# Layer one of a graph attention stage: four block products with W1 from seven half products instead of eight

### Which function is being tuned?

```python
def _gat_layer(x, W, a_src, a_dst, b, src, dst, n_nodes):
    h = x @ W
    e_src = h @ a_src
    e_dst = h @ a_dst
    e = jax.nn.leaky_relu(e_src[src] + e_dst[dst], NEG_SLOPE)
    m = jax.ops.segment_max(e, dst, num_segments=n_nodes)
    w = jnp.exp(e - m[dst])
    z = jax.ops.segment_sum(w, dst, num_segments=n_nodes)
    alpha = w / z[dst]
    out = jax.ops.segment_sum(h[src] * alpha[:, None], dst, num_segments=n_nodes)
    return out + b
...
h = _gat_layer(xn, W1, att_src1, att_dst1, b1, src, dst, n_nodes)   # xn: 1250 x 768, W1: 768 x 768, float32
h = jax.nn.relu(h)
out = _gat_layer(h, W2, att_src2, att_dst2, b2, src, dst, n_nodes)
```

### Which lines change?

Blocks two to five of layer one no longer call `product_pe`. The block's `yb` is taken as a two by two matrix A (two tiles of 125 rows by two halves of the 768 inner columns), and W1 as a two by two matrix B of 384 x 384. Seven half products of sums of these blocks, three matmuls each, replace eight. VectorE forms the four sums of W1's blocks once, after the first block, the four sums of A's blocks for each of the four blocks, and adds up the parts that come out; ScalarE copies one part from PSUM to SBUF. The sums need room, so two of the three first inputs of `mix_tile`, the first addend and two bias rows are loaded after layer one's last product instead of before it. On VectorE, z of the next block and the scores of the block after that now follow the finished rows.

```diff
+            def use_seven(self, w, sums, parts):
+
+                self.B11, self.B12, self.B21, self.B22 = (w[:, 3 * r:3 * r + 3, c * HALF:(c + 1) * HALF] for r in range(2) for c in range(2))
+                self.T1, self.T2, self.T3, self.T4, self.S1, self.S2, self.S3 = sums
+                self.U2, self.U4 = parts
+                self.A11, self.A12, self.A21, self.A22 = (yb[:, 3 * r:3 * r + 3, u * R:(u + 1) * R] for u in range(2) for r in range(2))
+
+            def weight_sums_dve(self, dve):
+                nc.vector.tensor_tensor(self.T3, self.B22, self.B12, ALU.subtract).then_inc(self.t_ready, 1)
+                dve.wait_ge(self.t_ready, 1)
+                nc.vector.tensor_tensor(self.T1, self.B12, self.B11, ALU.subtract).then_inc(self.t_ready, 1)
+                dve.wait_ge(self.t_ready, 2)
+                nc.vector.tensor_tensor(self.T2, self.B22, self.T1, ALU.subtract).then_inc(self.t_ready, 1)
+                dve.wait_ge(self.t_ready, 3)
+                nc.vector.tensor_tensor(self.T4, self.B21, self.T2, ALU.subtract).then_inc(self.t_ready, 1)
+
+            def row_sums_dve(self, dve, b, i):
+                dve.wait_ge(self.y_rd, b * 3 + 3)
+                if b:
+                    dve.wait_ge(self.o_mm, b * 2)
+                nc.vector.tensor_tensor(self.S1, self.A21, self.A22, ALU.add).then_inc(self.s_ready, 1)
+                dve.wait_ge(self.s_ready, i * 4 + 1)
+                nc.vector.tensor_tensor(self.S2, self.S1, self.A11, ALU.subtract).then_inc(self.s_ready, 1)
+
+            def more_row_sums_dve(self, dve, i):
+                nc.vector.tensor_tensor(self.S3, self.A11, self.A21, ALU.subtract).then_inc(self.s_ready, 1)
+                dve.wait_ge(self.p_mm, i * 6 + 2)
+                nc.vector.tensor_tensor(self.S2, self.A12, self.S2, ALU.subtract).then_inc(self.s_ready, 1)
+
+            def copy_part_act(self, act, i):
+                act.wait_ge(self.p_mm, i * 6 + 1)
+                if i:
+                    act.wait_ge(self.u_ready, i * 5)
+                nc.scalar.activation(self.U2[:R], ps[:R, 4, 0:HALF], ACT.Copy).then_inc(self.p_c, 1)
+
+            def seven_pe(self, pe, b, i, among=None):
+
+                def product(bank, lhs, rhs, first, last):
+                    for k in range(3):
+                        done = nc.tensor.matmul(ps[:R, bank, 0:HALF], lhs[:, k, :], rhs[:, k, :], start=(first and k == 0), stop=(last and k == 2),
+                                                skip_group_check=True)
+                    return done
+
+                if b:
+                    pe.wait_ge(self.o_rd, b * 2)
+                pe.wait_ge(self.y_rd, b * 3 + 2)
+                product(4, self.A11, self.B11, True, False).then_inc(self.p_mm, 1)
+                pe.wait_ge(self.t_ready, 4)
+                pe.wait_ge(self.s_ready, i * 4 + 2)
+                product(5, self.S2, self.T2, True, True).then_inc(self.p_mm, 1)
+                pe.wait_ge(self.y_rd, b * 3 + 3)
+                pe.wait_ge(self.p_c, i + 1)
+                product(4, self.A12, self.B21, False, True).then_inc(self.p_mm, 1)
+                if among:
+                    among()
+                product(6, self.S1, self.T1, True, False).then_inc(self.p_mm, 1)
+                pe.wait_ge(self.s_ready, i * 4 + 3)
+                product(7, self.S3, self.T3, True, False).then_inc(self.p_mm, 1)
+                pe.wait_ge(self.s_ready, i * 4 + 4)
+                pe.wait_ge(self.u_ready, i * 5 + 2)
+                product(6, self.S2, self.B22, False, True).then_inc(self.p_mm, 1)
+                pe.wait_ge(self.u_ready, i * 5 + 3)
+                product(7, self.A22, self.T4, False, True).then_inc(self.o_mm, 2)
+
+            def second_part_dve(self, dve, i):
+                dve.wait_ge(self.p_c, i + 1)
+                dve.wait_ge(self.p_mm, i * 6 + 2)
+                nc.vector.tensor_tensor(self.U2[:R], ps[:R, 5, 0:HALF], self.U2[:R], ALU.add).then_inc(self.u_ready, 1)
+
+            def rows_of_seven_dve(self, dve, b, i, to, addend):
+
+                left, right = slice(0, HALF), slice(HALF, D)
+
+                def finish_half(u, cols, of):
+                    nc.vector.scalar_tensor_tensor(to[u][:R, cols], of, rz[:R, u:u + 1], addend(u)[:R, cols], ALU.mult, ALU.add).then_inc(self.o_rd, 1)
+
+                dve.wait_ge(self.z_rd, b + 1)
+                dve.wait_ge(self.p_mm, i * 6 + 3)
+                nc.vector.scalar_tensor_tensor(to[0][:R, left], ps[:R, 4, 0:HALF], rz[:R, 0:1], addend(0)[:R, left], ALU.mult, ALU.add).then_inc(self.h_rd, 1)
+                dve.wait_ge(self.u_ready, i * 5 + 1)
+                dve.wait_ge(self.p_mm, i * 6 + 4)
+                nc.vector.tensor_tensor(self.U4[:R], ps[:R, 6, 0:HALF], self.U2[:R], ALU.add).then_inc(self.u_ready, 1)
+                dve.wait_ge(self.u_ready, i * 5 + 2)
+                dve.wait_ge(self.p_mm, i * 6 + 5)
+                nc.vector.tensor_tensor(self.U4[:R], ps[:R, 7, 0:HALF], self.U4[:R], ALU.add).then_inc(self.u_ready, 1)
+                dve.wait_ge(self.u_ready, i * 5 + 3)
+                nc.vector.scalar_tensor_tensor(to[1][:R, right], self.U4[:R], rz[:R, 1:2], addend(1)[:R, right], ALU.mult, ALU.add).then_inc(self.h_rd, 1)
+                dve.wait_ge(self.h_rd, i * 2 + 2)
+                dve.wait_ge(self.p_mm, i * 6 + 6)
+                nc.vector.tensor_tensor(self.U4[:R], ps[:R, 6, 0:HALF], self.U2[:R], ALU.add).then_inc(self.u_ready, 1)
+                dve.wait_ge(self.u_ready, i * 5 + 4)
+                finish_half(0, right, self.U4[:R])
+                dve.wait_ge(self.o_mm, b * 2 + 2)
+                nc.vector.tensor_tensor(self.U2[:R], ps[:R, 7, 0:HALF], self.U2[:R], ALU.add).then_inc(self.u_ready, 1)
+                dve.wait_ge(self.u_ready, i * 5 + 5)
+                finish_half(1, left, self.U2[:R])
...
-        mTe = [cut(AT_XT + 2 * T * 2 * R + K * R * u, K, R) for u in range(3)]
+        AT_T = AT_XT + 2 * T * 2 * R
+        AT_Q = AT_A + K * D + 2 * K * R
+        SUM = 3 * HALF
+        mTe = [cut(AT_R + N * 4, K, R)] + [cut(AT_T + K * R * u, K, R) for u in range(2)]
+        seven_sums = ([W1_s[:, 0:3, HALF:D]] + [cut(at, 3, HALF) for at in (AT_T, AT_T + SUM, AT_Q)]
+                      + [cut(at, 3, R) for at in (AT_T + 2 * SUM, AT_T + 2 * SUM + 3 * R, AT_Q + SUM)])
         W2_s = cut(AT_S1, K, D)
-        xe = [cut(AT_R + N * 4, D)] + [cut(AT_WQ + D * u, D) for u in range(2)]
+        xe = [cut(AT_T + 2 * K * R, D)] + [cut(AT_WQ + D * u, D) for u in range(2)]
...
+        g1.use_seven(W1_s, seven_sums, [junk4[:, a * HALF:(a + 1) * HALF] for a in range(2)])
...
+                for g in range(3):
+                    sp.wait_ge(mT_st[g], 16 * MT_GROUP.count(g))
+                sp.dma_start(mTe[0], mT_d[0]).then_inc(mld[0], 16)
+                sp.wait_ge(g1.o_mm, 2 * B)
+                sp.dma_start(mTe[1], mT_d[1]).then_inc(mld[1], 16)
+                load_x(0)
                 sp.dma_start(bo_row, bo.partition_broadcast(P)).then_inc(bold, 16)
                 sp.dma_start(bb_row, b2.partition_broadcast(P)).then_inc(bold, 16)
-                load_x(0)
-                for g in range(3):
-                    sp.wait_ge(mT_st[g], 16 * MT_GROUP.count(g))
-                for u in range(3):
-                    sp.dma_start(mTe[u], mT_d[u]).then_inc(mld[u], 16)
-                sp.wait_ge(g1.o_mm, 2 * B)
-                for u in range(1, 3):
-                    load_x(u)
+                load_x(1)
+                sp.dma_start(mTe[2], mT_d[2]).then_inc(mld[2], 16)
+                load_x(2)
...
+                    else:
+                        act.wait_ge(esd4, 4 * b)
+                        g1.copy_part_act(act, b - 1)
...
-                def finish(b, u):
-                    if b:
-                        dve.wait_ge(x2_st[u], b * 16)
-                    else:
-                        dve.wait_ge(b1ld, 16)
-                        dve.wait_ge(v_ld, 32)
+                def finish(u):
                     nc.vector.scalar_tensor_tensor(halves(x2s[u][:R]), ps[:R, 4 + 2 * u:6 + 2 * u, 0:HALF], rz[:R, u:u + 1], halves(b1_row[:R]),
                                                    ALU.mult, ALU.add).then_inc(g1.o_rd, 1)
+
+                def next_es_ed(b, u):
                     dve.wait_ge(o_r, b * 2 + (u + 1))
                     for n in range(2):
                         if b or u or n:
@@ -1493,15 +1603,37 @@
 
                 g1.z_dve(dve, 0)
                 for b in range(B):
+                    if b:
+                        g1.row_sums_dve(dve, b, b - 1)
                     if b + 1 < B:
-                        g1.score_dve(dve, b + 1)
+                        if b == 0:
+                            g1.score_dve(dve, 1)
                         g1.att_dve(dve, b + 1)
+                    if b:
+                        g1.more_row_sums_dve(dve, b - 1)
                     g1.invert_dve(dve, b)
-                    if b + 1 < B:
```

(38 more changed lines are left out.)

### What did one profiled run look like?

The page is one execution under the profiler, slowest core; times in us unless marked ns, Lnnn a source line. Parts: engine busy times, 40 slices in busy tenths (PEclk is TensorE's granted clock), DMA queues, the critical chain, the costliest instruction groups (busy, mean ns, idle before and its releaser), DMA issues.

```text
span 976.2 us, 11159 instructions
## 1 busy us (share of the span) xinstructions
PE 942.1 (96%) x4314; PEld 661.5 (68%) x4314; DVE 537.6 (55%) x926; ACT 206.0 (21%) x346; POOL 67.9 (7%) x118
## 2 busy tenths in 40 slices
PE   7999999999799999999999999999999999999995
PEld 7565666666455576868778655586877868666663
DVE  2779756642687695353541265447585763672222
ACT  4110222222244323312300001030312301121220
POOL 1110000000000000000000010000000000323331
PEclk9999999999999999999999999999999999999998
DMA  9984400000501234000000178383120212924430
GB/s 290 349 254 97 1 2 1 1 1 1 188 31 38 79 129 144 17 33 1 33 16 16 50 270 339 113 290 113 32 96 6 90 48 112 330 89 130 130 128 30
DMA packets 42883, 100.58 MB, mean 103 GB/s; under 512 B 8004, under 2 KB 18745, under 8 KB 42576
## 3 DMA queue, kind: packets, MB, share of 16 engines
q1 hardware_dynamic: 31360, 63.25, 20.9%
q0 software_dynamic: 4688, 20.87, 6.3%
q10 hardware_dynamic: 6784, 15.75, 4.5%
HBM read 76.59 MB, written 30.15 MB: 109 GB/s over the span
## 4 chain that ended last, share of the span: by engine, by line
PE 67%; DVE 4%; ACT 1%; issue 1%; DMA 0%; POOL 0%; DVEq 0%; POOLq 0%; ACTq 0%
PE ps L936 26%; PE ps L954 16%; PE ps L144 12%; PE ps L1933 5%; PE ps L1911 5%; PE ps L1895 1%; PE ps L1781 1%; DVE top L1423 0%; DVE mem L1420 0%; DMA mem<-xl_d,mem 0%; PE ps L1767 0%; ACT mem L1257 0%; PE ps L1921 0%; PE ps L945 0%; PE ps L1758 0%
## 5 line engine op out<-in xcount | busy, mean ns | idle before, releaser
L144 PE MATMUL ps<-mem 128*125 128x384 f32 (+1 forms) x960 | 325.6, 491 | 4.3 <-ACT mem L1266 1.8
L144 PEld LDWEIGHTS ps<-mem 128*125 128x125 f32 x960 | 175.8, 188 | 122.4 <-issue 8.9
L936 PE MATMUL ps<-mem 125*128 125x250 f32 x1200 | 256.4, 374 | 2.0 <-DVE mem L1512 1.1
L936 PEld LDWEIGHTS ps<-mem 125*128 125x128 f32 x1200 | 226.9, 190 | 30.6 <-DVE mem L1512 1.7
L954 PE MATMUL ps<-mem 128*125 128x384 f32 x480 | 158.2, 487 | 0.7 <-ACT mem L1262 0.7
L954 PEld LDWEIGHTS ps<-mem 128*125 128x125 f32 x480 | 88.5, 187 | 62.5 <-ACT mem L1262 1.0
L899 DVE SCALAR_TENSOR_TENSOR mem<-mem 125x2500 f32<-125x2500 f32 x10 | 27.6, 2763 | 84.3 <-PE ps L936 83.8
L879 ACT ACTIVATE mem<-mem,es 125x250 f32<-125x250 f32 x100 | 42.7, 492 | 134.1 <-issue 42.1
L1933 PE MATMUL ps<-mem 128*128 x156 | 53.5, 493 | 1.7 <-DVE mem L1695 1.0
L1911 PE MATMUL ps<-mem 128*128 x156 | 52.4, 485 | 0.0
L456 DVE TENSOR_TENSOR mem<-mem 128x2560 f16<-128x2560 f16 (+1 forms) x50 | 50.9, 1078 | 0.0
(11 more groups left out here) (228 smaller groups left out, 782.0 us busy)
## 6 DMA issues: line engine op xcount, KB each, us to landing
mem<-L_ffn_W SPq DMA_DIRECT2D x8, 1152.0 KB, 12.4
mem<-L_gnn_W SPq DMA_DIRECT2D x3, 2304.0 KB, 21.4
x_d<-mem ACTq DMA_DIRECT2D x10, 384.0 KB, 2.3
xa_d<-mem ACTq DMA_DIRECT2D x10, 384.0 KB, 4.3
mem<-x_d POOLq DMA_DIRECT2D x5, 768.0 KB, 10.4
mem<-xa_d SPq DMA_DIRECT2D x10, 384.0 KB, 4.1
mT_d<-mem SPq DMA_DIRECT2D x10, 375.0 KB, 3.1
mem<-mT_d SPq DMA_DIRECT2D x10, 375.0 KB, 6.8
```

Of the source, the lines that this page charges most:

```text
L144: last = nc.tensor.matmul(ps[:R, bank + a, 0:HALF + a * more], lhs[:, k, :], w[:, k, a * HALF:(a + 1) * HALF + a * more], start=(k == 0), ...
L936: last = nc.tensor.matmul(ps[:, n, k % 2 * 2 * R:(k % 2 + 1) * 2 * R], x_all[:R, j, k * P:(k + 1) * P], att[:R, j, :], start=(j == 0), sto ...
```

### How fast was the old version?

| what | us |
|---|---|
| median of 3 runs | 982.5 |
| lowest and highest | 977.84 and 982.52 |
| the profiled execution's own time | 977.97 |
| its span, first to last instruction | 976.2 |
| TensorE matmul busy in it (share of the span) | 942.1 (96%) |
| VectorE busy | 537.6 (55%) |
| ScalarE busy | 206.0 (21%) |
| mean granted TensorE clock | 0.994 of full speed |

### What did the forecast say?

TensorE was taken to bound the kernel where the change acts: 982.5 us, less 7.9 for four half products, plus 1 for all stalls, gives about 975.5; the prediction was 975 us, range 969 to 980.

### Did it help?

Change in run time: -0.66%.

The changed kernel took 974.36 us (median of 8 executions, 971.88 to 976.18) against 981.28 us for the kernel before on the same chip. The ratio is 0.9934, with a 95% interval of 0.9917 to 0.9952: 6.5 us less (4.7 to 8.1). The profiled execution took 976.18 us, with a span of 974.5 us.

A forecast was written before the change was run, and what follows sets the result against it.

The forecast's parts named there:

- the term for stalls: Over the whole kernel: 1 us allowed for all stalls, added to the forecast time.
- The size of a half product: W1 product in layer one's blocks: one half product of eight goes away, 1.97 us a block, 7.9 us over four.
- VectorE's additional work: About ten more operations a block, near 0.55 us each, and four sums of W1's blocks once, fitting VectorE's idle time.
- The tightest handover: Second half product: its two row sums end at about 502.45, the first half product at 502.74; a miss costs some tenths a block.
- The last scores: End of layer one: some 1.5 us later than at 562.0, still ahead of the first mix tile's end at 565.5.
- The input of the second mix tile: End of layer one: loaded only after the last product, taking 6.8 us within the first mix tile's 7.90 us.
- The seven transfers that now bunch behind layer one: Mix tiles two and three and the score row wait 8 to 10 us; with block stalls, time ends near 985 us.

### Why was the prediction right, and what was mis-sized?

The forecast was 975 us, and the changed kernel took 974.36 us where the kernel before took 981.28. The main cause is the one forecast. Layer one is bound by TensorE, and the changed kernel has one half product less in each of four blocks. From block two's first product to the first tile of the next stage it takes 131.67 us instead of 139.41, which is 7.74 us or 1.93 a block. With the eighth half product computed again and all else of the change kept, that stretch is back at 139.41 us and the kernel takes 982.7 us instead of 974.4. So neither VectorE's new order nor the handovers have a part in the gain.

That the number came within 1 us is in part luck. The sum took 7.9 us off 982.5, the median of three executions, and added 1 us for stalls. From 981.28, the median of eight, it gives 974.4. But single executions of the changed kernel ran from 971.88 to 976.18 us, and the term for stalls was an allowance and not worked out.

- The size of a half product was taken as an eighth of a block's 15.72 us, or 1.97 us. It measured 1.93. The 15.72 us run to the end of the last matmul, while the next aggregation starts after 15.57 us; an eighth of that is 1.95.
- VectorE's additional work was said to fit into its idle time. It is busy for 26 us more in the whole kernel, and in the fourth block its idle time during the aggregation shrank from 16.13 to 10.63 us. TensorE waited for none of the sums and parts.
- The tightest handover, the second row sum for the second half product, was put 0.3 us ahead of need. It ended at 502.09 where the engine needed it near 502.46, so it was met with about 0.4 us to spare.
- The last scores were to come 1.5 us later and still ahead of the first mix tile's end. They came 5.8 instead of 4.3 us after that tile began, and it lasts 7.9, so this cost nothing.
- The input of the second mix tile, loaded only after layer one's last product, was to arrive within the 7.90 us of the first tile, at 6.8 us for the load. It landed 3.8 us after its issue, and TensorE did not wait for it.
- The seven transfers that now bunch behind layer one were feared to make the mix tiles and the score row wait some 8 to 10 us, and were left, with all other stalls, at 1 us. They do delay the second layer's score row: its 4.9 KB store takes 3.5 to 5.1 us where it took 1.2. Most of that is slack. Then the reload of the layer's rows and W2 runs later and lies longer over the store of the attention columns, which makes one matmul tile wait. With the reload held back that wait was 0.20 us and the store took 2.91 us, against 1.71 and 5.17 in one execution of the changed kernel and 0.74 and 4.46 in another. With the bunch cut from seven transfers to five and the reload not held back, the wait stayed at 1.67 us.

The Trainium skill bears on the slow small stores: "DMA: Bandwidth & Descriptors", in the section "Queues, rings and completion order", says that a transfer's completion count is written only after every earlier write of the same DMA engine, whichever queue it came from. By that, a small store behind large transfers reports late. The traces agree: the score row's store took 1.23 us when the DMA engines were idle as it was issued (DMA share 0.00 in the 2.5 us before), 2.45 with five transfers bunched ahead of it and 3.5 to 5.1 with seven. No run separates that rule from the store's own data waiting its turn.

The term whose size stays open is the one for what is given back. The times show 6.5 us (4.7 to 8.1), and 7.3 us (4.4 to 10.1) when both kernels were run again, of the 7.74 us that layer one lost. Both intervals hold 7.74, so these times alone don't show that anything is given back. That something is shows in the kernel with the eighth half product put back: it is 1.8 us (0.6 to 3.2) slower than the kernel before, with the same 139.41 us for the four blocks. With the loads moved and the eight products kept, the time rose by 0.6 us, in an interval from 0.4 us less to 1.5 us more.

Where it goes differs between executions. In the first pair of profiles the stage behind layer one took 80.84 against 78.89 us, which looked like 1.95 us given back. In a second pair of the same two kernels it took 79.86 against 79.89. In one execution with the eighth half product put back it took 84.44, mostly because TensorE waited 3.24 us for the late columns and then ran a stretch at the lower clock. So the late loads lengthen a wait that also happens without them, by an amount that these runs don't settle. In the second pair another 0.4 us went after layer two began (340.1 against 339.7 us), and no run shows its cause.

The first two profiles also mislead in another way: their spans differ by only 1.7 us. Layer one's 7.7 us are there, less 1.95 us in the stage behind it, 2.7 us of a stretch long before layer one, where the slow clock cost the changed kernel's execution time and the other's none (below), 0.9 us in the very first stages, and 0.5 us from layer two on. The second pair, alike in the early stretch, differs by 7.3 us.

### What carries over to other kernels?

Where TensorE is busy without gaps and another engine idles (here VectorE, for 16 of the 41 us of a block), trading a matmul for additions on that engine pays nearly the matmul's whole time, if each sum is ready before its use: 1.93 of an estimated 1.97 us a block arrived here, with the tightest sum 0.4 us ahead. The buffers for the sums are the hidden price, since what they push aside must be loaded later, and a small store that others wait for then queues behind it. A wait of TensorE can cost more than its length where the clock falls behind it (3.24 us of wait and 1.7 of slow clock in one execution here, none of the latter behind a wait of 1.71). And one profile pair is not enough to find where a microsecond went: profile each kernel twice before a stall is put down to the change.

### What did the runs show of the hardware?

The granted clock of TensorE makes executions of one kernel differ, ahead of anything that the change touches. The windows of the kernel before, in its first and then its second profile: the stretch, its us, busy us of PE, PEld, DVE, ACT and POOL, granted clock, DMA share, GB/s.

```profile
254.60:257.20 2.60, 0.80 (x13) 0.66 (x11) 0.24 (x1) 2.33 (x4) 0.00 (x0) 1.00 0.75 208
257.20:260.60 3.40, 3.40 (x8) 1.70 (x8) 2.44 (x4) 0.71 (x2) 0.00 (x0) 0.57 1.05 389
```

```profile
258.00:262.60 4.60, 4.60 (x22) 2.69 (x22) 3.50 (x5) 0.82 (x2) 0.00 (x0) 1.00 1.05 385
266.70:271.40 4.70, 4.67 (x20) 2.96 (x21) 1.84 (x3) 1.41 (x3) 0.00 (x0) 0.64 0.02 3
```

In the first profile the engine was busy for 0.80 of 2.60 us, and then most of the next stretch went at 1.2 instead of 2.4 GHz (granted 0.57). Six matmul instructions took 3.67 us instead of 2.15, ahead of a wait for VectorE that shrank from 4.01 to 2.34 us, so the slow clock cost nothing. In the second profile the same matmuls, behind the same gap in the work, ran at full clock, the wait was 4.01 us long, and the clock fell behind it, where nothing hides it. Over eight profiles of six kernels this part of the program, from one group of L144 matmuls to another (246.03 to 287.87 in the first profile), took 41.8 us twice, 43.5 three times and 44.5 or 44.6 three times. Those are 2.7 us between executions, for the same instructions.

The Trainium skill, "TensorE: Matmul & The Clock Gate", in the section "What's actually happening", says that the gate's window runs freely and does not start with the kernel, so where the clock changes varies between runs. The traces agree that it varies: the slow stretch began near 257 us in two profiles and near 267 us in six, in the same part of the program. That a free-running window is the reason no run here shows.
